# Ternary rounding of the second feed-forward weight moved into the second sequence's attention stage, through a DRAM buffer

## The diff under test

The rounding of `w2` no longer has a stage of its own. In the second sequence's A3 loop each of the 16 tiles is followed by two chunks: POOL loads 128 x 1024 float32 (two buffers), DVE runs three operations and writes a bfloat16 tile `t2st`, and POOL stores that to a new DRAM tensor `t2q`. There is one `t2st`, so the second operation of a chunk waits until the chunk before it has been stored. At the start of F2, SP loads the 32 chunks of `t2q` into `tw`, 256 KB each, and PE waits for all of them. The first `hqs` load is queued behind them and waits, as before, for what its semaphore has counted.

```diff
+    t2q = nc.dram_tensor("t2q", [HC * 128, D], BF16, kind=ik).ap()
...
+        if s_i == NSEQ - 1:
+            q2st = Ea(nc.sbuf_tensor("q2st", [128, 2 * D], F32))
+            q2z = Ea(nc.sbuf_tensor("q2z", [128, D], F32))
+            t2st = Ea(nc.sbuf_tensor("t2st", [128, D], BF16))
+            w2_ld, w2_z, w2_st = {}, {}, {}
+
+            def emit_w2q_chunk(p, c):
+                par = c % 2
+                lsems = (dG, dW)
+                ssems = (gg, gW)
+                if c == 0:
+                    for cc in range(min(2, HC)):
+                        p.op("gpsimd", lambda g, cc=cc: g.dma_start(
+                            out=q2st[:, (cc % 2) * D:(cc % 2 + 1) * D],
+                            in_=w2T[cc * 128:(cc + 1) * 128, :]),
+                            inc=lsems[cc % 2], k=16)
+                        w2_ld[cc] = lsems[cc % 2].n
+                p.wait("vector", lsems[par], w2_ld[c])
+                p.op("vector", lambda v, par=par: v.tensor_scalar(
+                    out=q2z[:], in0=q2st[:, par * D:(par + 1) * D],
+                    scalar1=wqcols[:, 1:2], scalar2=None, op0=ALU.mult))
+                if c >= 1:
+                    p.wait("vector", ssems[(c - 1) % 2], w2_st[c - 1])
+                p.op("vector", lambda v: v.tensor_scalar(
+                    out=t2st[:], in0=q2z[:], scalar1=0.5, scalar2=None,
+                    op0=ALU.is_ge))
+                p.op("vector", lambda v: v.scalar_tensor_tensor(
+                    out=t2st[:], in0=q2z[:], scalar=-0.5, in1=t2st[:],
+                    op0=ALU.is_le, op1=ALU.subtract), inc=vv)
+                w2_z[c] = vv.n
+                p.wait("gpsimd", vv, w2_z[c])
+                p.op("gpsimd", lambda g, c=c: g.dma_start(
+                    out=t2q[c * 128:(c + 1) * 128, :],
+                    in_=t2st[:]), inc=ssems[par], k=16)
+                w2_st[c] = ssems[par].n
+                if c + 2 < HC:
+                    p.op("gpsimd", lambda g, cc=c + 2: g.dma_start(
+                        out=q2st[:, (cc % 2) * D:(cc % 2 + 1) * D],
+                        in_=w2T[cc * 128:(cc + 1) * 128, :]),
+                        inc=lsems[par], k=16)
+                    w2_ld[c + 2] = lsems[par].n
...
                     epi_q[qt] = (row0, par, sto, dep, ldsem)
+                    if s_i == NSEQ - 1:
+                        for c in (2 * qt, 2 * qt + 1):
+                            if c < HC:
+                                emit_w2q_chunk(p, c)
...
-    quantize_weights(w2T, HC, D, 1)
...
         p.wait("sync", dX, dX.n)
         p.wait("sync", dXb, dXb.n)
+        p.wait("sync", dG, dG.n)
+        p.wait("sync", dW, dW.n)
+        p.wait("sync", gg, gg.n)
+        p.wait("sync", gW, gW.n)
+        for c in range(HC):
+            sem = dS if c % 2 == 0 else dSb
+            p.op("sync", lambda s, c=c: s.dma_start(
+                out=tw[:, c * D:(c + 1) * D],
+                in_=t2q[c * 128:(c + 1) * 128, :]), inc=sem, k=16)
+        t2_dS, t2_dSb = dS.n, dSb.n
+        p.wait("tensor", dS, t2_dS)
+        p.wait("tensor", dSb, t2_dSb)
         hq_ld = {}
```

More of the change, by code:

```diff
@@ L173, in build_program @@
     gg = Sem(E(nc.semaphore("gg")))
+    dW = Sem(E(nc.semaphore("dW")))
+    gW = Sem(E(nc.semaphore("gW")))
     p = PB(nc, "P0")
@@ L638, in build_program @@
                     epi_q[qt] = (row0, par, sto, dep, ldsem)
+                    if s_i == NSEQ - 1:
+                        for c in (2 * qt, 2 * qt + 1):
+                            if c < HC:
+                                emit_w2q_chunk(p, c)
+                if s_i == NSEQ - 1:
+                    for c in range(2 * NGRP * NQT, HC):
+                        emit_w2q_chunk(p, c)
                 qt_last = NGRP * NQT - 1
@@ L1070, in build_program @@
     p.wait("gpsimd", dG, dG.n)
+    p.wait("gpsimd", dW, dW.n)
+    p.wait("gpsimd", gg, gg.n)
+    p.wait("gpsimd", gW, gW.n)
     p.run()
```

## What the kernel has to compute

```python
def weight_quant(w):
    scale = 1.0 / jnp.clip(jnp.mean(jnp.abs(w)), 1e-05)
    return jnp.clip(jnp.round(w * scale), -1, 1) / scale
...
h = bit_linear(x, w1)          # (.., 1024) -> (.., 4096), activations rounded to 8 bits
h = depthwise_conv1d(h.transpose(0, 2, 1), conv_w, conv_b)
h = jax.nn.silu(h.transpose(0, 2, 1))
return bit_linear(h, w2)       # (.., 4096) -> (.., 1024)
```

## Baseline

| what | value |
|---|---|
| time, median of 2 runs | 4882.6 us (4874.87 to 4890.33) |
| time of the profiled execution | 4837.22 us |
| its span, slowest core | 4835.7 us (cores: 4819.5 to 4835.7) |
| DVE busy | 3280.2 us (68%) |
| PE busy | 1819.1 us (38%) |
| ACT busy | 968.3 us (20%) |
| POOL busy | 26.2 us (1%) |
| DMA | 258.95 MB, mean 54 GB/s |

### One profiled run, no edit

The page is one execution under the profiler, slowest core; times in us unless marked ns, Lnnn a source line. Parts: engine busy times, 40 slices in busy tenths (PEclk is TensorE's granted clock), DMA queues, the critical chain, the costliest instruction groups (busy, mean ns, idle before and its releaser), DMA issues. The chain is left out here.

```text
span 4835.7 us, 35003 instructions; the slowest of 8 cores (4819.5 to 4835.7 us)
## 1 busy us (share of the span) xinstructions
PE 1819.1 (38%) x8500; PEld 919.8 (19%) x8500; DVE 3280.2 (68%) x4522; ACT 968.3 (20%) x1773; POOL 26.2 (1%) x52
## 2 busy tenths in 40 slices
PE   0046433256433114333332333223332332107999
PEld 0022111022111002112111121112211121003444
DVE  3313488823588767888888888888888888873334
ACT  2200122200122103222222222222222222100111
POOL 0000000000000000000000000000000000000000
PEclk9998767678767557666666665666566566558999
DMA  5521531111111140000000000000000000045443
GB/s 167 156 37 37 104 58 52 42 33 48 53 46 48 42 151 7 24 24 1 24 24 24 22 3 24 24 24 0 24 24 24 24 1 18 18 135 167 160 144 109
DMA packets 189264, 258.95 MB, mean 54 GB/s; under 512 B 63490, under 2 KB 131330, under 8 KB 187012
## 3 DMA queue, kind: packets, MB, share of 16 engines
q1 hardware_dynamic: 163716, 197.95, 13.7%
q0 software_dynamic: 6912, 16.78, 2.6%
q10 hardware_dynamic: 18432, 41.97, 2.4%
HBM read 188.47 MB, written 75.52 MB: 55 GB/s over the span
## 5 line engine op out<-in xcount | busy, mean ns | idle before, releaser
L871 PE MATMUL ps_a<-xqF,tw 128*128 128x258 bf16 (+1 forms) x1024 | 215.7, 381 | 1005.6 <-DVE ubuf L882 777.2
L895 ACT ACTIVATE vt<-ubuf,cbcol,cwcol 128x256 f32<-128x256 f32 x512 | 308.0, 602 | 921.0 <-DVE ubuf L882 891.7
L592 PE MATMUL ps_s<-kf,qf 128*128 128x512 bf16 x1024 | 289.7, 453 | 507.6 <-ACT disc L610 505.2
L871 PE MATMUL ps_s<-xqF,tw 128*128 128x258 bf16 (+1 forms) x2048 | 316.6, 309 | 53.1 <-DVE ubuf L882 50.2
L871 PEld LDWEIGHTS ps_a<-xqF,tw 128*128 128x128 bf16 x1024 | 123.5, 128 | 1082.2 <-issue 1041.4
L819 DVE TENSOR_TENSOR accb<-accb,rbuf 128x2048 bf16<-128x2048 bf16 x256 | 313.5, 1225 | 20.1 <-issue 1.3
L759 DVE SCALAR_TENSOR_TENSOR vt<-ubuf,cwcol,vt 128x256 f32<-128x256 f32 x512 | 248.1, 485 | 84.0 <-issue 55.3
L766 DVE SCALAR_TENSOR_TENSOR vt<-ubuf,cwcol,vt 128x256 f32<-128x256 f32 x512 | 248.1, 485 | 40.0 <-issue 2.1
L1034 PE MATMUL ps_c<-tw,hq 128*128 128x512 bf16 x512 | 195.3, 381 | 198.4 <-DMA hq<-hqs 198.4
L774 ACT ACTIVATE ubuf<-vt 128x256 f32<-128x256 f32 x512 | 214.0, 418 | 270.0 <-DVE vt L766 252.5
L918 PE MATMUL ps_c<-identf,maxM 128*128 128x128 f32 x64 | 19.1, 454 | 642.5 <-DVE maxM L911 642.5
(11 more groups left out here) (137 smaller groups left out, 3036.3 us busy)
## 6 DMA issues: line engine op xcount, KB each, us to landing
hqs<-hqst SPq DMA_DIRECT2D x16, 2048.0 KB, 8.9
wstage<-w1T SPq DMA_DIRECT2D x8, 2048.0 KB, 10.2
wstage<-w2T SPq DMA_DIRECT2D x32, 512.0 KB, 4.3
xres<-x_tm SPq DMA_DIRECT2D x32, 512.0 KB, 3.7
x1s<-x1t ACTq DMA_DIRECT2D x32, 512.0 KB, 10.1
qstage<-w1T SPq DMA_DIRECT2D x8, 2048.0 KB, 8.9
qstage<-w2T SPq DMA_DIRECT2D x32, 512.0 KB, 3.2
xres<-x1s SPq DMA_DIRECT2D x32, 512.0 KB, 7.8
```

Source lines behind the costliest of these rows:

```text
L592: t.matmul(ps_s[kb][:, 0:KBW], qf[:, dc * S + qcol: dc * S + qcol + 128], kf[:, dc * S + kb * KBW: dc * S + (kb + 1) * KBW], start=(dc == ...
L871: lo=lo, hi=hi, w0=w0, W=W: t.matmul(bank[:, 0:W], tw[:, dc * H + hc * 128: dc * H + hc * 128 + 128], xqF[:, (par * DC + dc) * WW + (lo - w0):
L895: p.op("scalar", lambda sc, hc=hc: sc.activation(out=vt1[:, (hc % 4) * T1W2:(hc % 4) * T1W2 + T1], in_=ubuf[:, hc * T1W2 + 1:hc * T1W2 + 1 ...
```

## Timing with the edit

New time over old: 1.0229, so slower.

| | before | after |
|---|---|---|
| time, median | 4856.06 us (4827.09 to 4892.69, 10 runs) | 4969.43 us (4941.78 to 5022.72, 11 runs) |
| ratio, 95% interval | | 1.0229 (1.0179 to 1.028) |
| spans of the 8 cores, profiled execution | 4819.5 to 4835.7 us | 4933.4 to 4988.0 us |

The kernel became 2.3% slower, about 111 us by the ratio; the interval goes from 1.8% to 2.8%. 4969 us lies in the forecast range. In the profiled execution after, the cores of one die had a lower granted clock (0.678 to 0.685) than the others (0.700 to 0.704), so the stages are compared on core 1, in the other die: its span was 4835.7 us before and 4936.5 us after, 100.8 us more.

A forecast was written before the change was run, and what follows sets the result against it. The prediction took DVE to bound both places the change touches. From 4882.6 us, about 154 us added in the loop less 72 us gained at F2 gave 4965 us, 1.7% more, with a range of 4925 to 5010 us.

The forecast's parts named there:

- The step that DVE bounds the loop, so that DVE work put there lengthens a tile by its full size: Second sequence's attention loop: DVE busy 22.20 of 27.32 us a tile, so chunks add 3.05 us each, 6.1 us a tile.
- The step that the first tile hides most of its share in the 7.60 us in which DVE waits for scores: First tile of the second sequence's loop: the added work mostly fills DVE's idle 7.60 us, so this tile pays 2 us.
- The step that the wait on the first chunk's store is about 4 us a tile: Second chunk of each loop tile: DVE waits about 4 us for the `t2st` store; with chunks, fifteen tiles pay 152 us.
- The step that the last stage starts about 50 us after the last store of `hqs` (its input), where it took 122: Start of F2: 8.9 us store, 28 us weights plus 2 us latency, 10.1 us first `hqs` tile; 72 us gained.
- The sum: Whole kernel: 4882.6 us plus 154 us in the loop less 72 us at F2 makes 4965 us, 1.7% more.
- The strongest way to the other side: Loop: store waits and part of the chunks slip into DVE's free time; it pays perhaps 60 us, kernel about 4870 us.

## Looking back

### Why the prediction was right about the direction and short on the size

**Main cause.** The rounding of `w2` was taken out of a stage of its own and put into a loop that DVE bounds, so it costs there its full DVE time, and a round trip through DRAM was added. On core 1 the second sequence's attention loop of 16 tiles grew from 450.3 to 626.4 us: 98 us of DVE chunks and 87 us in which DVE stood on the store of its single staging tile `t2st`, less 7.6 us that were hidden. At the start of the last stage (the second feed-forward product) 122.2 us became 51.25 us, 71 us back. With a second staging tile alone the 87 us vanished (loop 544.1 us); with the rounding and DVE's waits left out for 31 of 32 chunks and all transfers kept the kernel was 1.1% faster than before (4798.6 against 4854.0 us, ratio 0.9888). The DVE time that stayed is the larger part, the wait on the store nearly as large.

**The step that DVE bounds the loop, so that DVE work put there lengthens a tile by its full size.** Right. Three operations of 0.75, 0.69 and 1.22 us with gaps made 3.06 us a chunk, forecast 3.05. DVE's busy time in the loop grew by 85.5 us (440.70 less 355.22), what the removed stage had on DVE (85.49).

**The step that the first tile hides most of its share in the 7.60 us in which DVE waits for scores.** Right: that wait fell from 7.60 to 0.17 us, and no other tile had such a wait to fill.

**The step that the wait on the first chunk's store is about 4 us a tile.** This term was mis-sized. In the 15 tiles for which 60 us had been put in, DVE waited 85.0 us on core 1, 5.7 us each: 25 us too little. (With the first tile it is 87.1 us, and up to 97.6 us on the other cores.) The estimate took the landing of an early 256 KB load on POOL's queue, 3.5 us, added for the hand-over and the write, and did not ask what other queues had pending. The wait was near 4 us in hardly any tile: with nothing slow pending it is 2.1 us, so in the first tile, and so in all 16 tiles (33.4 us in sum) once the scales of a tile (`f1s`) went out as one run of 512 bytes and not as 128 writes of 4 bytes. Those writes, issued by ACT some 10 us earlier, hold back the completion of what is issued behind them on another queue. The warning stood in the trace before, unread. In the window of one tile (1318 to 1346 us, core 1) half a kilobyte of `f1s` took longer to land than 512 KB of `xres`, a load, and than the two big stores of its own queue:

```profile
xres<-x_tm SPq DMA_DIRECT2D x1, 512.0 KB, 3.2
x1s<-x1t ACTq DMA_DIRECT2D x1, 512.0 KB, 11.1
xqs<-xqt ACTq DMA_DIRECT2D x1, 256.0 KB, 11.8
f1s<-cols ACTq DMA_DIRECT2D x1, 0.5 KB, 14.5
```

**The step that the last stage starts about 50 us after the last store of `hqs` (its input), where it took 122.** Right: 51.25 us on core 1, 47.1 to 51.2 us over the 8 cores, against 122.0 to 124.5 us. The three parts can be read: 4430.81 to 4440.06 for the last `hqs` store (9.3 us, forecast 8.9), 4440.06 to 4469.45 for loading the rounded weights into `tw` (29.4, forecast 30), 4469.45 to 4482.06 for the first `hqs` tile (12.6, forecast 10.1).

**The sum.** +82 us was forecast. Core 1 of the profiled executions gives +100.8 us and the timed medians +113 us. Of the 19 us to core 1 the store's wait gives 25 and the rest of the kernel, outside the two places, -4; the other terms were right within 3 us. Most of what lies between 101 and 113 us is that core 1 paid least: the two places together cost 105 us there and 101 to 112 us over the 8 cores. The remainder was not traced to the change. The slowest core of the profiled execution, core 4, had lost 45 us against core 1 before its loop began (1276.7 against 1231.9 us), ahead of everything that the change touches. That the forecast time itself, 4965 us, came so near the median of 4969 us was in part luck: the median of 4882.6 us that it started from lay 27 us above the later one of 4856.06 us, which nearly made up for the 31 us missing in the sum. On the chances the runs don't decide: the ratio of 1.0229 lies among "slower by over 2%" (given 0.31), but its interval of 1.0179 to 1.0280 reaches into "within 2%" (given 0.66).

**The strongest way to the other side,** waits slipping into free time beside the scores, needed free time of DVE in the loop. Only the first tile had it.

### What to carry to other kernels

Before moving work off a serial stage, look at which engine bounds the place where it goes: DVE work moved into a DVE-bound loop earns nothing, and here 98 us were paid for a stretch that gave back 71 us. A single staging tile between an engine and a store put the store's whole completion on the path once for every pair of chunks; a second tile cost 2 KB a partition and removed all 87 us. Before a price is put on such a wait, read how long the stores already in that loop take to land. Where a wait on a small or simple store is longer than its bytes explain, look at what was issued on the other queues just before it, tiny scattered writes above all, and store such columns as one run.

### What was not expected of the hardware

128 writes of 4 bytes into one 512-byte row of DRAM took a median of 13.3 us to land, and a 256 KB store issued on another queue some 10 us later completed 5.6 to 8.4 us after its issue in 13 of 16 tiles on core 1, instead of 2.3 us. Its packets had all started within 2.0 us of the issue in 11 of the 16 tiles, late ones among them; it was the last step of its semaphore that came late, 0.6 us after the last step of the other queue's. With the 128 writes made one run the same store completed in 2.3 to 2.4 us in every tile, and the drain at the loop's end was 10 us shorter. The Trainium skill, page "DMA: Bandwidth & Descriptors", section "Specifications", says that transfers under 512 B are done as read-modify-write; the 13.3 us fit that. The run that cures it changes three things at once, the size of a write, their number (128 to 1) and the partitions read (128 to 1), so which of them makes the scales slow wasn't separated.

Even a store issued ahead of the small writes can be late. In the kernel before, the 512 KB of `x1s` go out 2.3 us before `f1s`, and on core 1 they took a median of 10.6 us to land in the second loop, though in 15 of 16 tiles all their packets had started within 2.2 us. In the changed kernel the median was 2.8 us, and with `f1s` in one run their 16 steps were complete within 3.0 us in every tile. What holds them back in the kernel before is open.

In the last stage, which PE bounds, the same work took 33 us longer at a lower granted clock. Core 6, windows of that stage in the kernel before, then after:

```profile
4376.00:4824.00 448.00, 435.40 (x1988) 198.14 (x2025) 174.18 (x288) 51.06 (x129) 0.00 (x0) 0.99 0.44 141
```

```profile
4490.00:4974.00 484.00, 473.56 (x2007) 208.28 (x2048) 174.16 (x288) 51.05 (x129) 0.00 (x0) 0.92 0.41 133
```

A mean of 0.99 is the 2.4 GHz level almost throughout. The mean of 0.92 isn't a part at the 1.2 GHz level (0.50): between 4639 and 4800 us the granted clock stood at 0.81 while PE was as busy as ever, and fewer matmuls went through. A stretch of 100 us in the kernel before, then after:

```profile
4586.00:4686.00 100.00, 99.47 (x456) 45.30 (x463) 38.10 (x63) 10.89 (x28) 0.00 (x0) 1.00 0.50 158
```

```profile
4700.00:4800.00 100.00, 99.38 (x375) 41.44 (x381) 32.05 (x53) 8.98 (x23) 0.00 (x0) 0.81 0.38 124
```

From the first product of the last stage to the end it took 453.1 us on this core before and 486.6 us after, while cores 0 to 5 had 453.5 to 454.6 us in the kernel after. Cores 4 and 5 had lost their time earlier: they began the second loop at 1276.7 and 1283.9 us, against 1221.8 and 1228.0 us before, with a mean granted clock of 0.71 and 0.73 between 400 and 600 us against 0.81. Both losses lie outside the two places that the change touches; why the clock fell is open.
